# One basis product per group of sixteen tiles in the first gather stage, and TensorE signals given from drains

## The chip, the cores and the metric

The kernel runs on one core of a Trainium2 chip. The metric is the time of one execution on the device in microseconds (us), as the median of several runs. Beside it stands one profiled execution, from which every row below is read.

## The reference

Two graph layers on 6250 nodes of 128 features and 100000 edges, each followed by a residual and a layer norm. The first layer is the one that the change touches:

```
W_rel = einsum('rb,bdf->rdf', w_comp, weight)             # 32 relations, 8 basis matrices
seg   = etype * n_nodes + dst
agg   = segment_sum(h[src] * norm, seg, n_rels * n_nodes).reshape(32, n_nodes, 128)
node  = relu(einsum('rnd,rdf->nf', agg, W_rel) + h_bias + h @ loop_weight)
x     = layernorm(x + node)
```

The second layer looks up h[src] and h[dst] of every edge, applies two products with a batch norm and a relu behind each, sums by dst, divides by the count, adds h, and takes a relu, a residual and a layer norm again. The edges are sorted by dst.

## The kernel before

Edges are cut into tiles of 128 (`TILE`), four tiles to a chunk (`TPC`), four chunks to a group (`CPG`), so sixteen tiles to a group (`TPG`) and eight to a half (`TPP`). There are 49 groups (`NG`). The first gather stage runs over the groups; `by_pairs` writes the first two and the last group out and puts the others in a loop of two per turn. `h` is the parity of the group.

For each tile GpSimd (POOL) issues one indirect DMA that gathers 128 rows of x into `G` (line 641). `G` holds two groups; `take(pool, g_free)` (line 638) waits, once per chunk, until a chunk's place is free. The destinations of a tile lie in a window of 24 nodes (`TWIN`). The steps for a group are these.

VectorE (DVE) builds for every tile a scaled one-hot `soh` of 8 bases times 24 nodes (`scaled_hot`, line 1254). TensorE (PE) multiplies each gathered tile with it (`scaled_sums`, line 727, matmul on line 736) into PSUM banks 0 to 3, and the last matmul of each chunk gives `z_ready`. ScalarE (ACT) copies the chunk to `zs` (`copy_z`, line 981) and gives the chunk's place in `G` back. Then TensorE multiplies the copied sums with the eight basis matrices (`basis_product`, line 740, matmul on line 745) into bank 4 or 5, once for each half of a group: eight matmuls of 192 columns, which the trace records as sixteen. VectorE adds the result, tile by tile, into 24 columns of `ACC` at a node that it reads from `firsts` into registers (`firsts_of`, line 451; `add_tile`, line 1262, add on line 1265). The adds may overlap in `ACC`, so each waits for the one before through the semaphore `added`.

In the same pass TensorE turns 128 rows of x (line 772, into bank 7) and multiplies them with the loop weight (line 781), and VectorE adds that too (line 1322). Every second group, 24 small matmuls look up the coefficients of the next 32 tiles (`look_up_coef`, line 715, bank 4), and VectorE scales them (`scale_coef`, line 1234).

The order on TensorE for group g is: sums of its first half, basis product of the second half of group g-1, turning of x, sums of its second half, basis product of its own first half (with the coefficients ahead of it), loop product. On VectorE, `half(g, h, use, 0)` adds the second half of group g-1 and builds one-hots for group g+1, `half(g, h, use, 1)` adds the first half of group g and builds the rest. Behind the last group stand eight more adds (lines 1329 and 1330). Only then VectorE begins `residual0` (line 1354), from which the centred products (line 811), the two tables, the store of `btab`, and the second gather (line 655, waits on lines 648 and 649) follow one after the other.

The second gather stage already gives its chunk signals from a drain on TensorE (line 880).

Of the kernel before, what the change touches and what calls it, by code (L numbers as in the profile page):

```python
# [25 lines left out]
P = 128  # L26
# [8 lines left out]
D = 128  # L35
TILE = 128
# [37 lines left out]
def gnn_kernel(nc, x, src, dst, etype, norm, weight, w_comp, loop_w, h_bias,  # L74
# [34 lines left out]
    with ctx:  # L109
# [72 lines left out]
        BIG_N = 15 * 1024  # L182
# [27 lines left out]
        zs = part(2 * TPP * ZW).rearrange("p (s t k n) -> p s t k n", s=2, t=TPP, k=B)  # L210
# [471 lines left out]
        def _(pe):  # L682
# [32 lines left out]
            def look_up_coef():  # L715
                take(pe, rel_oh_ready)
                for b in range(TPR):
                    for a in range(3):
                        mm = pe.matmul(PS[:, 4, 2 * P + b * TPC * B:2 * P + (b + 1) * TPC * B], rel_oh[:, b * TILE:(b + 1) * TILE],
                                       wbd_p[:, a, :], start=(a == 0), stop=(a == 2), skip_group_check=True)  # L720
                return mm
# [5 lines left out]
            def scaled_sums(h, use, p, chunks=(0, 1), copied=True):  # L727
                if 0 in chunks:
                    take(pe, soh_ready)
                for c in chunks:  # L730
                    k = 2 * p + c
                    reached(pe, "pe", x_gathered[CPG * h + k], 16 * TPC * (use + 1))
                    if copied:
                        take(pe, z_copied)
                    for q in range(TPC):
                        mm = pe.matmul(PS[:, 2 * c + q // 2, (q % 2) * ZW:(q % 2 + 1) * ZW], G[:, h, TPC * k + q, :],  # L736
                                       soh[:, p, TPC * c + q, :, :].rearrange("p k n -> p (k n)"), start=True, stop=True)
                    mm.then_inc(z_ready, 1)

            def basis_product(p, coef_too):  # L740
                take(pe, seg_free)
                if coef_too:
                    look_up_coef()
                for b in range(B):
                    mm = pe.matmul(PS[:, 4 + p, 0:TPP * TWIN], basis[:, b, :], zs[:, p, :, b, :],  # L745
                                   start=(b == 0), stop=(b == B - 1), skip_group_check=True)
                mm.then_inc(seg_ready, 1)

            def add_messages(wide_tiles):
                def one(g, h, use):  # L750
# [17 lines left out]
                    if not (isinstance(g, int) and g == 0):  # L768
                        basis_product(1, False)
                    reached(pe, "pe", x_in[h], 16 * (use + 1))  # L770
                    take(pe, loop_done)
                    pe.transpose(PS[:, 7, 0:P], xn[:, h, 0:D], ident[:, :]).then_inc(xwT_ps, 1)
                    if last(g, NG):
                        scaled_sums(h, use, 1, (0,))
                        take(pe, z_copied)
                        basis_product(0, False)
                    else:
                        scaled_sums(h, use, 1)
                        basis_product(0, h == 0)
                    take(pe, xwT_ready)  # L780
                    pe.matmul(PS[:, 7, P:2 * P], loop_s[:, :], XT[:, bass.ds(g * TNODES, TNODES)], start=True, stop=True).then_inc(loop_ps, 1)
# [3 lines left out]
                basis_product(1, False)  # L785
# [175 lines left out]
        def _(act):  # L961
# [19 lines left out]
            def copy_z(g, h, use):  # L981
                for k in range(CPG):
                    p, c = k // 2, k % 2
# [4 lines left out]
                    act.activation(zs[:, p, TPC * c:TPC * (c + 1), :, :].rearrange("p (a q) k n -> p a (q k n)", a=2),  # L988
# [147 lines left out]
        def _(dve):  # L1136
# [97 lines left out]
            def scale_coef(c):  # L1234
                tiles = bass.ds(c * TPC * TPR, TPC * TPR)
                nrm = normT[:, tiles].rearrange("p (q b o) -> p q b o", q=TPC, o=1).to_broadcast([P, TPC, TPR, B])
                step(dve.tensor_tensor(coef[:, tiles, :].rearrange("p (q b) k -> p q b k", q=TPC),
                                       PS[:, 4, 2 * P:2 * P + TPC * TPR * B].rearrange("p (b q k) -> p q b k", b=TPR, q=TPC),
                                       nrm, ALU.mult))
# [22 lines left out]
            def add_tile(at, p, t):  # L1262
                acc = ACC[:, bass.ds(at, TWIN)]
                take(dve, added)
                dve.tensor_tensor(acc, acc, PS[:, 4 + p, t * TWIN:(t + 1) * TWIN], ALU.add).then_inc(added, 1)  # L1265

            def add_messages(wide_tiles):
# [21 lines left out]
                def half(g, h, use, p):  # L1289
                    first = isinstance(g, int) and g == 0 and p == 0  # L1290
                    before = TPG * g - TPP if p == 0 else TPG * g
# [3 lines left out]
                    if not first:  # L1295
                        starts = firsts_of(dve, before, TPP)
                        take(dve, seg_ready)
                        if more and h == 0 and p == 1:
                            scale_coef(use + 1)
                    if more:  # L1300
                        take(dve, soh_free)
                    for j in range(TPP):
                        if not first:
                            add_tile(starts[j], 1 - p, j)
                        if more:
                            scaled_hot(g + 1, p, j)
                    if not first:
# [4 lines left out]
                def one(g, h, use):  # L1312
# [5 lines left out]
                    if last(g, NG):  # L1318
                        last_starts.extend(firsts_of(dve, TPG * NG - TPP, TPP))
# [5 lines left out]
                    dve.sem_inc(added, 1)  # L1325
                    dve.sem_inc(loop_done, 1)
                last_starts = []
                by_pairs(dve, NG, one)
                take(dve, seg_ready)
                for t in range(TPP):  # L1330
                    add_tile(last_starts[t], 1, t)
# [15 lines left out]
            take(dve, seg_free)  # L1347
# [302 lines left out]
```

## Time and profile before

| | |
|---|---|
| median of 3 runs | 2634.54 us (2634.09 to 2635.66) |
| the profiled execution | 2634.43 us |
| its span, first to last instruction | 2632.6 us |
| first gather, first to last issue | 11.2 to 995.5 us |
| second gather, first to last issue | 1054.0 to 2031.4 us |
| busy shares over the span | PE 72%, POOL 60%, DVE 51%, ACT 24% |

The busy shares are means over stages that differ. POOL stands near seven tenths in every slice of both gather stages, and the gaps between its gathers are the time that issuing one takes. PE stands between 6 and 9 tenths there at a granted clock of 0.8 to 0.9 in the first gather stage and 0.5 in the second. A row of the profile gives a group of matmul records with its start and length; the ends of matmuls are modelled.

### The profile page before, as it was taken

The numbers are of one execution on the slowest core, as the hardware profiler recorded it, in microseconds if no ns is written. First come the engines' busy times: TensorE is split into PE (matmuls) and PEld (weight loads), VectorE is DVE, ScalarE is ACT, GpSimd is POOL, SyncE is SP. The second block draws the span as 40 slices with busy tenths as digits, with TensorE's granted clock in tenths as the row PEclk, the third lists the DMA queues.
The fourth block names the chain that finished last, engine by engine and source line by source line (L and its number), as shares of the span: only waits on it lengthen the run. The fifth ranks groups of instructions, "written<-read, shape, count | busy, mean of one in ns | idle before, by whom it ended". The sixth has DMA issues, their size and how long they took to land. (4 is left out here: it accounts for less than half of the span.)

```text
span 2632.6 us, 43559 instructions
## 1 busy us (share of the span) xinstructions
PE 1886.9 (72%) x10210; PEld 1453.2 (55%) x10211; DVE 1349.8 (51%) x3581; ACT 632.3 (24%) x1031; POOL 1592.5 (60%) x1718
## 2 busy tenths in 40 slices
PE   4767767676777666576666666666665998999995
PEld 3766666666666666343333333333333333999994
DVE  5543444344344443654444444444444777777775
ACT  3211111111111115311111111111111665444443
POOL 6777777777777771777777777777777000910003
PEclk9988898888888899655555555555555999999998
DMA  4222222222222222543333334334333886344442
GB/s 105 72 70 67 71 63 72 72 63 73 71 64 71 68 54 60 156 146 114 112 122 121 112 112 131 114 112 127 116 113 105 277 282 238 117 150 148 143 143 65
DMA packets 131549, 295.74 MB, mean 112 GB/s; under 512 B 35837, under 2 KB 78354, under 8 KB 119200
## 3 DMA queue, kind: packets, MB, share of 16 engines
q1 hardware_dynamic: 73200, 140.32, 16.7%
q0 software_dynamic: 50176, 102.86, 15.1%
q10 hardware_dynamic: 8112, 51.91, 5.0%
q14 instruction: 43, 0.35, 0.0%
q8 instruction: 18, 0.29, 0.0%
HBM read 231.77 MB, written 63.18 MB: 112 GB/s over the span
## 5 line engine op out<-in xcount | busy, mean ns | idle before, releaser
L655 POOL DMA_INDIRECT G<-btab,srcT x784 | 739.7, 943 | 296.2 <-issue 181.6
L641 POOL DMA_INDIRECT G<-in_x,srcT x784 | 746.6, 952 | 247.1 <-issue 181.3
L736 PE MATMUL PS<-BIG,G 128*128 128x192 f32 x1568 | 353.7, 378 | 276.7 <-PEq L56 276.4
L848 PE MATMUL PS<-ident,G 128*128 128x128 f32 x784 | 213.0, 427 | 356.6 <-PEq L56 356.6
L736 PEld LDWEIGHTS PS<-BIG,G 128*128 128x128 f32 x1568 | 296.0, 218 | 309.4 <-issue 308.8
L848 PEld LDWEIGHTS PS<-ident,G 128*128 128x128 f32 x784 | 140.2, 217 | 450.2 <-issue 450.2
L988 ACT ACTIVATE BIG<-PS 128x768 f32<-128x768 f32 x196 | 158.8, 810 | 791.7 <-ACTq L56 791.3
L745 PE MATMUL PS<-BIG 128*128 128x192 f32 x1568 | 327.1, 370 | 1.4 <-PEq L56 1.4
L1256 DVE SCALAR_TENSOR_TENSOR BIG<-PS,dst0T,BIG 128x192 f32<-128x192 f32 x784 | 322.7, 414 | 10.0 <-issue 5.1
L1408 DVE TENSOR_SCALAR ohT<-PS,node_col 80x512 bf16<-80x512 f32 x196 | 146.4, 747 | 339.0 <-DVEq L56 334.5
L1056 ACT ACTIVATE BIG<-PS 128x512 f32<-128x512 f32 x196 | 117.0, 597 | 845.5 <-ACTq L56 845.5
L745 PEld LDWEIGHTS PS<-BIG 128*128 128x128 f32 x1568 | 316.3, 226 | 1.6 <-issue 1.6
L1265 DVE TENSOR_TENSOR ACC<-ACC,PS 128x24 f32 x784 | 134.0, 171 | 331.5 <-DVEq L56 331.2
L853 PE MATMUL PS<-ohT,BIG 80*128 80x512 bf16 x588 | 291.4, 633 | 2.7 <-PEq L56 2.7
L920 PE MATMUL PS<-fc1sT,G 128*128 128x128 f32 x1568 | 216.4, 282 | 2.6 <-DVEq L1528 1.5
L1435 DVE BATCH_NORM_STATS2 stats<-BIG 128x6 f32<-128x512 f32 x192 | 131.2, 684 | 162.2 <-DVEq L56 159.9
L934 PE MATMUL PS<-BIG 128*128 128x80 f32 x1568 | 198.9, 270 | 0.0
L678 POOL TENSOR_SCALAR X<-X,ln_st,ln_r 128x128 f32<-128x128 f32 x24 | 20.2, 854 | 291.4 <-DVEq L1611 291.4
L920 PEld LDWEIGHTS PS<-fc1sT,G 128*128 128x128 f32 x1568 | 192.4, 194 | 3.1 <-DVEq L1528 1.8
L934 PEld LDWEIGHTS PS<-BIG 128*128 128x128 f32 x1568 | 190.6, 192 | 0.0
L1100 ACT ACTIVATE G<-BIG,small 128x512 f32<-128x512 f32 x188 | 137.8, 803 | 207.7 <-ACTq L56 207.7
L900 PE MATMUL PS<-G,fc1T 128*128 128x512 f32 x392 | 174.9, 602 | 12.2 <-PEq L56 11.3
(177 smaller groups left out, 1791.2 us busy)
## 6 DMA issues: line engine op xcount, KB each, us to landing
spill<-BIG ACTq DMA_DIRECT2D x49, 1024.0 KB
BIG<-spill SPq DMA_DIRECT2D x94, 512.0 KB, 5.4
BIG<-spill SPq DMA_DIRECT2D x47, 1024.0 KB, 4.9
G<-in_x,srcT POOLq DMA_INDIRECT x784
G<-btab,srcT POOLq DMA_INDIRECT x784
typ_i<-in_edge_type SPq DMA_DIRECT2D x97, 128.0 KB
BIG<-atab SPq DMA_DIRECT2D x196, 60.0 KB
atab<-BIG SPq DMA_DIRECT2D x12, 384.0 KB, 2.8
```

Source lines behind the costliest of these rows:

```text
L641: nc.gpsimd.indirect_dma_start(out=G[:, g % 2, t, :], out_offset=None, in_=x, in_offset=bass.IndirectOffsetOnAxis(ap=srcT[:, TPG * g + t:T ...
L655: nc.gpsimd.indirect_dma_start(out=G[:, g % 2, t, :], out_offset=None, in_=btab[:, :], in_offset=bass.IndirectOffsetOnAxis(ap=srcT[:, TPG ...
L736: mm = pe.matmul(PS[:, 2 * c + q // 2, (q % 2) * ZW:(q % 2 + 1) * ZW], G[:, h, TPC * k + q, :], soh[:, p, TPC * c + q, :, :].rearrange("p ...
L745: mm = pe.matmul(PS[:, 4 + p, 0:TPP * TWIN], basis[:, b, :], zs[:, p, :, b, :], start=(b == 0), stop=(b == B - 1), skip_group_check=True)
L848: pe.matmul(PS[:, 2 + k, q * TILE:(q + 1) * TILE], G[:, h, TPC * k + q, :], ident[:, :], start=(q == 0), stop=False, is_transpose=True, sk ...
L853: mm = pe.matmul(PS[:, 2 + k, :], aw[0:WIN, k, a, :], ohT[0:WIN, k % 2, :], start=False, stop=(a == 2), skip_group_check=True)
L900: pe.matmul(PS[:, CPG * h + k, :], fc1T[:, :], hot[:, h, k * CHUNK:(k + 1) * CHUNK], start=True, stop=True).then_inc(e2_ready, 1)
L920: mm = pe.matmul(PS[:, k, q * D:(q + 1) * D], hot[:, h, t * TILE:(t + 1) * TILE], fc1sT[:, :], start=True, stop=True)
L934: mm = pe.matmul(PS[:, 4 + k, 0:WIN], R2[:, k, q, :], oh3[:, k, q, :], start=(q == 0), stop=(q == TPC - 1))
L988: act.activation(zs[:, p, TPC * c:TPC * (c + 1), :, :].rearrange("p (a q) k n -> p a (q k n)", a=2), PS[:, 2 * c:2 * c + 2, 0:2 * ZW], ACT ...
L1256: ins = dve.scalar_tensor_tensor(out=soh[:, p, j, :, :], in0=over(steps0, B, TWIN), scalar=dst0T[:, bass.ds(t, 1)], in1=each(coefs[:, bass ...
L1408: dve.tensor_scalar(ohT[0:WIN, k % 2, :], PS[0:WIN, k % 2, :], node_col[0:WIN, 0:1], None, ALU.is_equal).then_inc(ohT_ready, 1)
```

## The change

`basis_product` now runs once per group, over sixteen tiles: eight matmuls of 384 columns in the place of two times eight of 192. It covers group g-1 and runs in group g, behind the sums of the first half, and writes bank 4 or 5 by the parity of the group. `zs` holds two whole groups (BIG grows from 15 to 18 times 1024 columns). The last group keeps two products of a half each. VectorE adds all sixteen tiles of group g-1 during group g: tiles 0 to 7 in `half` 0, tiles 8 to 15 in `half` 1, and gives `seg_free` once. Behind the last group stand sixteen adds in two halves, and the registers of each half are read right ahead of its wait. The signals `z_ready`, `xwT_ps`, `seg_ready` and `loop_ps` come from `pe.drain()` or a `sem_inc` behind one, no longer from a matmul. The coefficients are looked up into bank 7, behind the loop product, and scaled behind the loop add. One `take(dve, seg_free)` behind the stage goes.

```diff
-        BIG_N = 15 * 1024
+        BIG_N = 18 * 1024
-        zs = part(2 * TPP * ZW).rearrange("p (s t k n) -> p s t k n", s=2, t=TPP, k=B)
+        zs = part(2 * TPG * ZW).rearrange("p (s t k n) -> p s t k n", s=2, t=TPG, k=B)
...
-                    mm.then_inc(z_ready, 1)
-
-            def basis_product(p, coef_too):
+                    pe.drain().then_inc(z_ready, 1)
+
+            def basis_product(h, half=None):
+                tiles = slice(0, TPG) if half is None else slice(TPP * half, TPP * (half + 1))
+                bank = 4 + (1 - h if half == 1 else h)
                 take(pe, seg_free)
-                if coef_too:
-                    look_up_coef()
                 for b in range(B):
-                    mm = pe.matmul(PS[:, 4 + p, 0:TPP * TWIN], basis[:, b, :], zs[:, p, :, b, :],
+                    mm = pe.matmul(PS[:, bank, tiles.start * TWIN:tiles.stop * TWIN], basis[:, b, :], zs[:, h, tiles, b, :],
                                    start=(b == 0), stop=(b == B - 1), skip_group_check=True)
-                mm.then_inc(seg_ready, 1)
...
                     if not (isinstance(g, int) and g == 0):
-                        basis_product(1, False)
+                        basis_product(1 - h)
                     reached(pe, "pe", x_in[h], 16 * (use + 1))
                     take(pe, loop_done)
-                    pe.transpose(PS[:, 7, 0:P], xn[:, h, 0:D], ident[:, :]).then_inc(xwT_ps, 1)
+                    pe.transpose(PS[:, 7, 0:P], xn[:, h, 0:D], ident[:, :])
+                    pe.drain().then_inc(xwT_ps, 1)
+                    if not (isinstance(g, int) and g == 0):
+                        pe.sem_inc(seg_ready, 1)
                     if last(g, NG):
                         scaled_sums(h, use, 1, (0,))
                         take(pe, z_copied)
-                        basis_product(0, False)
+                        basis_product(h, 0)
+                        pe.drain().then_inc(seg_ready, 1)
                     else:
                         scaled_sums(h, use, 1)
-                        basis_product(0, h == 0)
                     take(pe, xwT_ready)
-                    pe.matmul(PS[:, 7, P:2 * P], loop_s[:, :], XT[:, bass.ds(g * TNODES, TNODES)], start=True, stop=True).then_inc(loop_ps, 1)
+                    pe.matmul(PS[:, 7, P:2 * P], loop_s[:, :], XT[:, bass.ds(g * TNODES, TNODES)], start=True, stop=True, skip_group_check=True)
+                    if h == 0 and not last(g, NG):
+                        look_up_coef()
+                    pe.drain().then_inc(loop_ps, 1)
                 by_pairs(pe, NG, one)
                 scaled_sums((NG - 1) % 2, NG // 2, 1, (1,), copied=False)
                 take(pe, z_copied, 2)
-                basis_product(1, False)
+                basis_product((NG - 1) % 2, 1)
+                pe.drain().then_inc(seg_ready, 1)
...
                 def half(g, h, use, p):
-                    first = isinstance(g, int) and g == 0 and p == 0
-                    before = TPG * g - TPP if p == 0 else TPG * g
+                    first = isinstance(g, int) and g == 0
...
                     if not first:
-                        starts = firsts_of(dve, before, TPP)
-                        take(dve, seg_ready)
-                        if more and h == 0 and p == 1:
-                            scale_coef(use + 1)
+                        starts = firsts_of(dve, TPG * g - TPG + TPP * p, TPP)
+                        if p == 0:
+                            take(dve, seg_ready)
...
                         if not first:
-                            add_tile(starts[j], 1 - p, j)
+                            add_tile(starts[j], 4 + 1 - h, TPP * p + j)
                         if more:
                             scaled_hot(g + 1, p, j)
-                    if not first:
+                    if not first and p == 1:
                         take(dve, added)
                         dve.sem_inc(added, 1)
                         dve.sem_inc(seg_free, 1)
...
-                    if last(g, NG):
-                        last_starts.extend(firsts_of(dve, TPG * NG - TPP, TPP))
                     take(dve, loop_ps)
...
+                    if h == 0 and not last(g, NG):
+                        scale_coef(use + 1)
                     dve.sem_inc(loop_done, 1)
-                last_starts = []
                 by_pairs(dve, NG, one)
-                take(dve, seg_ready)
-                for t in range(TPP):
-                    add_tile(last_starts[t], 1, t)
+                for p in range(2):
+                    starts = firsts_of(dve, TPG * (NG - 1) + TPP * p, TPP)
+                    take(dve, seg_ready)
+                    for j in range(TPP):
+                        add_tile(starts[j], 4 + (NG - 1 + p) % 2, TPP * p + j)
...
             take(dve, added)
-            take(dve, seg_free)
```

## Rows read from the trace of the kernel before

**Rows 1.** The two gather lines: durations of one in ns, first and last start.

```profile
L641 POOL DMA_INDIRECT G<-in_x,srcT x784: 940/944/1951, 11.2 to 995.5; - x196
...
L655 POOL DMA_INDIRECT G<-btab,srcT x784: 940/944/953, 1054.0 to 2031.4; - x196
```

**Rows 2.** Waits of POOL from 300 to 500 us: total, times, longest.

```profile
POOL G L641 <- POOLq L56: 12.2, 40, 0.3
```

**Rows 3.** Stretches of 20 us: busy of PE, PEld, DVE, ACT, POOL; clock; DMA.

```profile
50.00:70.00 20.00, 19.46 (x133) 18.70 (x132) 11.12 (x43) 6.82 (x10) 15.12 (x17) 1.00 0.35 88
...
440.00:460.00 20.00, 14.84 (x83) 14.29 (x79) 8.24 (x34) 3.57 (x6) 15.12 (x17) 0.84 0.22 56
460.00:480.00 20.00, 14.56 (x91) 13.84 (x90) 8.56 (x34) 3.86 (x6) 15.12 (x17) 0.84 0.32 81
...
1100.00:1120.00 20.00, 16.23 (x67) 8.46 (x64) 11.46 (x22) 2.98 (x5) 15.10 (x16) 0.50 0.45 151
```

**Rows 4.** Timeline of PE at the last group: start, length, instruction, [idle before].

```profile
983.28 1.54 PE L736 MATMUL PS<-BIG,G 128*128 128x192 f32 x8 [0.61 <-PEq L56]
988.34 2.90 PE L736 MATMUL PS<-BIG,G 128*128 128x192 f32 x8 [3.52 <-PEq L56]
991.03 4.15 PE L745 MATMUL PS<-BIG 128*128 128x192 f32 x16
995.02 0.27 PE L772 MATMUL PS<-ident,xn 128*128 128x128 f32 x1
...
996.43 2.76 PE L745 MATMUL PS<-BIG 128*128 128x192 f32 x16
999.03 0.38 PE L781 MATMUL PS<-X,loop_s 128*128 128x128 f32 x2
...
1002.65 2.84 PE L745 MATMUL PS<-BIG 128*128 128x192 f32 x16 [1.36 <-PEq L56]
```

**Rows 5.** Timeline of DVE at the last group and behind it.

```profile
995.54 0.18 DVE L1265 TENSOR_TENSOR ACC<-ACC,PS 128x24 f32 x1 [8.22 <-DVEq L56]
...
998.40 0.18 DVE L1265 TENSOR_TENSOR ACC<-ACC,PS 128x24 f32 x1 [0.23 <-DVEq L56]
999.85 0.18 DVE L1265 TENSOR_TENSOR ACC<-ACC,PS 128x24 f32 x1 [1.27 <-DVEq L56]
...
1002.29 0.18 DVE L1265 TENSOR_TENSOR ACC<-ACC,PS 128x24 f32 x1 [0.23 <-DVEq L56]
1003.08 0.18 DVE L1265 TENSOR_TENSOR ACC<-ACC,PS 128x24 f32 x1 [0.60 <-DVEq L56]
1004.45 0.35 DVE L1322 SCALAR_TENSOR_TENSOR ACC<-PS,bn_in,ACC 128x128 f32<-128x128 f32 x1 [1.19 <-DVEq L56]
1005.84 0.18 DVE L1265 TENSOR_TENSOR ACC<-ACC,PS 128x24 f32 x1 [1.03 <-DVEq L56]
...
1008.68 0.18 DVE L1265 TENSOR_TENSOR ACC<-ACC,PS 128x24 f32 x1 [0.23 <-DVEq L56]
1009.32 1.89 DVE L1354 SCALAR_TENSOR_TENSOR ACC<-ACC,X 128x512 f32<-128x512 f32 x3 [0.45 <-DVEq L56]
```

**Rows 6.** Timeline of DVE early in the stage, where adds and one-hots alternate.

```profile
64.04 0.35 DVE L1322 SCALAR_TENSOR_TENSOR ACC<-PS,bn_in,ACC 128x128 f32<-128x128 f32 x1 [0.23 <-DVEq L56]
65.77 0.18 DVE L1265 TENSOR_TENSOR ACC<-ACC,PS 128x24 f32 x1 [1.38 <-DVEq L56]
...
68.68 0.17 DVE L1265 TENSOR_TENSOR ACC<-ACC,PS 128x24 f32 x1
```

**Rows 7.** Timeline of PE in the second gather stage, around one drain.

```profile
1104.39 0.60 PE L837 MATMUL PS<-BIG,onesb 2*128 2x512 bf16 x1
1105.67 1.08 PE L848 MATMUL PS<-ident,G 128*128 128x128 f32 x4 [0.68 <-PEq L56]
```

**Rows 8.** Timeline of POOL: the last gather of x, the first of btab.

```profile
995.48 0.94 POOL L641 DMA_INDIRECT G<-in_x,srcT  x1 [0.30 <-issue]
1053.96 0.94 POOL L655 DMA_INDIRECT G<-btab,srcT  x1 [57.54 <-DMA btab<-bst]
```

More of the change, by code:

```diff
@@ L718, in look_up_coef @@
                     for a in range(3):
-                        mm = pe.matmul(PS[:, 4, 2 * P + b * TPC * B:2 * P + (b + 1) * TPC * B], rel_oh[:, b * TILE:(b + 1) * TILE],
+                        mm = pe.matmul(PS[:, 7, 2 * P + b * TPC * B:2 * P + (b + 1) * TPC * B], rel_oh[:, b * TILE:(b + 1) * TILE],
                                        wbd_p[:, a, :], start=(a == 0), stop=(a == 2), skip_group_check=True)
@@ L982, in copy_z @@
                 for k in range(CPG):
-                    p, c = k // 2, k % 2
+                    c = k % 2
                     take(act, z_ready)
@@ L987, in copy_z @@
                         act.sem_inc(soh_free, 1)
-                    act.activation(zs[:, p, TPC * c:TPC * (c + 1), :, :].rearrange("p (a q) k n -> p a (q k n)", a=2),
+                    act.activation(zs[:, h, TPC * k:TPC * (k + 1), :, :].rearrange("p (a q) k n -> p a (q k n)", a=2),
                                    PS[:, 2 * c:2 * c + 2, 0:2 * ZW], ACT.Copy).then_inc(z_copied, 1)
@@ L1237, in scale_coef @@
                 step(dve.tensor_tensor(coef[:, tiles, :].rearrange("p (q b) k -> p q b k", q=TPC),
-                                       PS[:, 4, 2 * P:2 * P + TPC * TPR * B].rearrange("p (b q k) -> p q b k", b=TPR, q=TPC),
+                                       PS[:, 7, 2 * P:2 * P + TPC * TPR * B].rearrange("p (b q k) -> p q b k", b=TPR, q=TPC),
                                        nrm, ALU.mult))
@@ L1260, in scaled_hot, with add_tile @@
                     ins.then_inc(soh_ready, 1)
-            def add_tile(at, p, t):
+            def add_tile(at, bank, t):
                 acc = ACC[:, bass.ds(at, TWIN)]
                 take(dve, added)
-                dve.tensor_tensor(acc, acc, PS[:, 4 + p, t * TWIN:(t + 1) * TWIN], ALU.add).then_inc(added, 1)
+                dve.tensor_tensor(acc, acc, PS[:, bank, t * TWIN:(t + 1) * TWIN], ALU.add).then_inc(added, 1)
             def add_messages(wide_tiles):
```

## The prediction

> **What bounds the kernel now.** I read the two gather lines first. Both run 784 gathers at a median of 944 ns, from 11.2 to 995.5 us and from 1054.0 to 2031.4 us [rows 1]. Divided by the 783 steps that is 1.257 us for one gather in the first stage and 1.248 us in the second, so issuing gathers sets the pace of both. The waits of POOL come next: from 300 to 500 us all the waits on `g_free` are 40 of at most 0.3 us [rows 2], which is the gap that every gather has before it. POOL never stands for a place in `G`. The second stage already signals from drains and keeps the same pace, so a drain does not make a gather faster. The stretches of 20 us come third: TensorE is busy 14.84 and 14.56 us of 20 at a clock of 0.84 [rows 3]. It has some 5 us to spare per group, and `G` lets it fall behind by most of a second group (20 us) before POOL feels it.
>
> The place where other engines do set the time is the end of the stage. The last gather starts at 995.48 us and the first of the second stage at 1053.96, released by the store of `btab` [rows 8]. Between them everything is one chain that begins when the last add on VectorE is over, with line 1354 at 1009.32 [rows 5]. Whatever moves that start moves the rest of the kernel with it, since the second stage is paced by POOL again. So the change is worth what it does to two things: the time TensorE needs per group, which is hidden, and the last adds, which are not.
>
> **The change part by part, inside the stage.**
>
> The basis product. Sixteen records of 192 columns take 2.60 us from start to start at the upper clock level (996.43 to 999.03) [rows 4], twice per group 5.2 us. With 384 columns the moving part doubles and the number halves, 5.2 us again; fewer weight loads can save at most a few tenths, which are hidden. I take nothing.
>
> The drains. Six per group: four for the chunks, one behind the turning, one behind the loop product. Before, the next work starts without a gap: the turning starts at 995.02 and the next product at 996.43 right behind its forerunner [rows 4]. In the second stage a drain leaves 0.68 us before the next product [rows 7]. Between 0 and 0.68 us each, six cost 0 to 4.1 us of TensorE per group; I take 0.68, since that is the same instruction. The work that hides it is the idle time of 5.2 to 5.4 us per 20 [rows 3]. If that cover were gone, each further microsecond per group would cost 49 us less the slack in `G`.
>
> The Trainium skill, "PSUM — Partial Sum Buffer", section "Engine vs sequencer instructions", speaks against this part: it says to attach the signal to the instruction that produces the data, and that a drain waits for the engine to go fully idle. The trace agrees as to the idling (0.68 us); by that rule the change pays 4.1 us per group of TensorE's time, by the rows it is covered.
>
> VectorE inside the stage. The waiting `take(seg_ready)` now stands ahead of eight adds and, with them, of the one-hots for the first half of group g+1, so the product of sixteen tiles stands in a ring: basis product, turning and drain, eight pairs of add and one-hot, two chunks of sums. Eight pairs take 65.77 to 68.68 for seven and 0.5 for the last, 3.4 us [rows 6]. The ring is 5.2 + 1.0 + 0.4 + 3.4 + 2 x (1.54 + 0.68) = 14.4 us at the upper level, under the 19.96 us that sixteen gathers take (16 x 1.2475, the second stage's pace). Hidden. The later coefficients (0.75 us at most, every second group) and the loop signal behind them have no reader until the next group. The moved bank and the larger buffer cost nothing; no DMA is moved past another on SP or POOL.
>
> So I leave the last gather at 995.5 us.
>
> **The change at the end of the stage.** Two terms.
>
> When the first add of the last group can start. The second chunk's sums start with its gather at 988.34, 2.90 us long at the lower level (1.54 at the upper) [rows 4]. TensorE was idle for 3.52 us before them; after the change it is idle there as long or longer, so I keep the 2.90 us, to 991.24. A drain: 991.9. The old product, started at 991.03, took 3.99 us to the turning at 995.02 where 2.60 would do at the upper level and 5.2 at the lower; x/5.2 + (3.99 - x)/2.60 = 1 gives x = 2.8, so the level rose near 993.8. The new product of 5.2 us does 1.9/10.4 = 0.18 of itself until then and the rest in 4.25 us, to 998.05. Turning 0.27, drain, signal and start on VectorE some 0.4: 998.7 in the place of 995.54, that is +3.2 us. Bounds: +0.2 (all at the upper level, 988.34 + 1.54 + 0.68 + 5.2 = 995.8 and no cost for the drains behind), +4.5 (level rising a microsecond or two later).
>
> How long VectorE takes from there. Before, 24 adds, the loop add and two blocks of eight register reads took 995.54 to 1008.86, 13.3 us [rows 5]. After, there are 32 adds, because both halves of group 47 and both of group 48 now lie behind a product made in the last group, and three blocks. Eight more adds at 0.41 (995.54 to 998.40 for seven) are +3.3. A block costs about 1.0: from an add at 998.40 to the next at 999.85 are 1.45 us, less the plain step of 0.41. Another such block is +1.0; its bounds are 0 (reads wholly beside the add before) and 1.45. The block ahead of the loop add goes elsewhere: 1003.08 to 1004.45 becomes some 0.6, -0.8; the step behind the loop add, 1.39 from its start (of which part was a wait for TensorE's product of 1002.65), becomes the 1.73 of 64.04 to 65.77, which has a block in it [rows 4 to 6], +0.3. The step between the halves of group 47 loses two signals, -0.4. Sum +3.4, to 16.7 us. One add in the old chain came 0.4 late (1002.29 to 1003.08); I leave it in.
>
> The last product cannot be late in this: it waits for `seg_free`, given behind the sixteenth add, near 1006, and needs 2.84 us and a drain, to 1009.5, while VectorE wants it near 1011.5. At the lower level it would need 5.2 and come about level.
>
> The `take` that goes saves under 0.2 us; I take 0.1. Sum: 3.2 + 3.4 - 0.1 = +6.5 us. The profiled execution took 2634.43 us, 0.11 under the median, so 2634.4 + 6.5 = 2640.9 us, +0.25%. By the bounds (-3.0 to +1.3 for the start, -1.5 to +1.2 for blocks and late adds) the mechanism alone gives 2636.4 to 2643.5.
>
> **The rivals.**
>
> The same mechanism at its short end. The rise of the level comes early and the register reads go beside the adds: +2 to +5 us, 2636.5 to 2639.5. For it: the level differs from group to group (1.54 and 2.90 in neighbouring rows [rows 4]). Against it: the gap ahead of 988.34 only grows.
>
> TensorE binds the very end. The last product stands behind `seg_free`, starts after an idle time at the lower level, and VectorE waits for it: 1 to 3 us on top, 2642 to 2645. Against it: 2 us of margin at the upper level.
>
> TensorE becomes the bound of the whole stage, slower by far. If its clock stays at the lower level, a group needs 4 x 2.90 + 10.4 + 0.3 + 2 x 0.4 + 6 x 0.68 = 27.2 us, over the 19.96 of the gathers, which is the point from which it decides. 49 groups from 48 us on end near 1380 us, +375 us, about 3010 us. For it: in the second stage, with drains, the granted clock is 0.50 although TensorE is busy 16.23 of 20 us. Against it: in this stage it was granted 1.00 when it was saturated from 50 to 70 us [rows 3], and the product without a drain in it is now longer.
>
> The Trainium skill, "TensorE: Matmul & The Clock Gate", section "Part 1: The HAM clock gate", says that throttled is the default and activity releases it; six forced idle moments per group speak for this rival by that rule, one unbroken product of 5.2 us against it.
>
> The change gains. The first stage's pace is 0.009 us per gather behind the second's, 783 of which are 7 us. If the drains took that away, 2634 us would come out with the longer end, and less if the end were hidden too. Against it: the excess shows in the gathers themselves (1951 ns for the longest [rows 1]), not in waits.
>
> **How the numbers follow.** Forecast 0.55, its short end 0.22, TensorE at the end 0.13, TensorE in the whole stage 0.05, a gain or no effect 0.05. A measurement of this kernel can tell some 0.2% from no change, which is 5.3 us or 2639.8. Of the forecast's 0.55 about four fifths lie above that, with the two slow rivals 0.61 slower; the short end, the rest of the forecast and half of the last case are 0.36 the same; 0.03 faster. The likeliest time is 2640.9; the range 2636 to 2645 holds the first three cases.
>
> **What would show it.** Right: the last gather of x still starts at 995 to 996 us; line 1354 starts at 1015 to 1016; the first add of the last group at 998 to 999, and 32 adds with three larger gaps behind it; the second gather begins near 1060 and all later stages keep their lengths; waits on `g_free` stay at 0.3 us. Wrong: waits of POOL over 0.3 us in the first stage, a granted clock near 0.5 there, a last gather before 990 us, or a start of line 1354 before 1012.

## The result, and the profile after

| | before | after |
|---|---|---|
| median of 8 runs | 2634.41 us | 2641.10 us (2638.22 to 2644.92) |
| ratio, 95% interval | | 1.0027 (1.0018 to 1.0036) |
| the profiled execution | 2634.43 us | 2641.62 us |
| its span | 2632.6 us | 2639.2 us |

The forecast was 2640.9 us with a range of 2636 to 2645. The changed kernel is slower by 6.7 us by the medians, more than the 0.2% that can be told from no change at the middle of its interval and just under it at the lower end. One of the eight runs of before was disturbed (5411.95 us); the ratio leaves it out, and the median without it is 2634.28 us.

The two gather lines come first, as in [rows 1]: durations of one in ns, first and last start.

```profile
L641 POOL DMA_INDIRECT G<-in_x,srcT x784: 940/944/1537, 11.0 to 995.8; - x196
...
L655 POOL DMA_INDIRECT G<-btab,srcT x784: 940/944/954, 1058.6 to 2036.0; - x196
```

The last gather of x starts at 995.8 where it was 995.5. The first of btab starts at 1058.6, 4.6 us late, and its stage is as long as before (977.4 us). The first gather stage itself has neither won nor lost, as the waits of POOL from 400 to 600 us say too (total, times, longest), against [rows 2]:

```profile
POOL G L641 <- POOLq L56: 11.9, 39, 0.3
```

There is one exception, near the start of the stage, where a gather has 0.96 us before it:

```profile
54.71 0.94 POOL L641 DMA_INDIRECT G<-in_x,srcT  x1 [0.96 <-POOLq L56]
```

The next view is the stretch from 60 to 980 us in one piece: its length, busy time of PE, PEld, DVE, ACT and POOL, the clock, and DMA's share and GB/s. First before, then after.

```profile
60.00:980.00 920.00, 653.50 (x3681) 617.41 (x3680) 394.44 (x1597) 159.43 (x234) 696.29 (x735) 0.86 0.26 68
```

```profile
60.00:980.00 920.00, 649.31 (x2970) 460.50 (x2970) 396.93 (x1578) 159.73 (x235) 696.31 (x735) 0.90 0.26 69
```

TensorE issues 711 records fewer in it and is busy 4.2 us less, which is as good as nothing: the same columns pass. The granted clock rose from 0.86 to 0.90. POOL's time is the same to 0.02 us.

What is lost lies between the last gather and line 1359, the `residual0` that was line 1354 before. These are the rows of TensorE there, to be laid beside [rows 4]: start, length, instruction, idle time before.

```profile
984.21 1.54 PE L736 MATMUL PS<-BIG,G 128*128 128x192 f32 x8 [0.77 <-PEq L56]
...
988.65 1.54 PE L736 MATMUL PS<-BIG,G 128*128 128x192 f32 x8 [2.90 <-PEq L56]
990.42 5.40 PE L746 MATMUL PS<-BIG 128*128 128x384 f32 x16 [0.23 <-PEq L56]
...
995.65 0.27 PE L772 MATMUL PS<-ident,xn 128*128 128x128 f32 x1
...
1005.25 2.84 PE L746 MATMUL PS<-BIG 128*128 128x192 f32 x16 [1.40 <-PEq L56]
```

The product of sixteen tiles starts 0.6 us earlier than the old product of eight did (990.42 for 991.03), and takes 5.40 us. The turning, behind which `seg_ready` is given, starts at 995.65 and not at 995.02. VectorE's first add comes 0.5 us behind the turning's end, as its rows show, against [rows 5]:

```profile
996.46 0.18 DVE L1272 TENSOR_TENSOR ACC<-ACC,PS 128x24 f32 x1 [8.51 <-DVEq L56]
...
999.31 0.18 DVE L1272 TENSOR_TENSOR ACC<-ACC,PS 128x24 f32 x1 [0.23 <-DVEq L56]
1000.18 0.18 DVE L1272 TENSOR_TENSOR ACC<-ACC,PS 128x24 f32 x1 [0.69 <-DVEq L56]
...
1003.03 0.18 DVE L1272 TENSOR_TENSOR ACC<-ACC,PS 128x24 f32 x1 [0.23 <-DVEq L56]
1003.78 0.35 DVE L1325 SCALAR_TENSOR_TENSOR ACC<-PS,bn_in,ACC 128x128 f32<-128x128 f32 x1 [0.56 <-DVEq L56]
1005.40 0.18 DVE L1272 TENSOR_TENSOR ACC<-ACC,PS 128x24 f32 x1 [1.26 <-DVEq L56]
...
1008.25 0.18 DVE L1272 TENSOR_TENSOR ACC<-ACC,PS 128x24 f32 x1 [0.23 <-DVEq L56]
1009.22 0.18 DVE L1272 TENSOR_TENSOR ACC<-ACC,PS 128x24 f32 x1 [0.79 <-DVEq L56]
...
1012.08 0.18 DVE L1272 TENSOR_TENSOR ACC<-ACC,PS 128x24 f32 x1 [0.23 <-DVEq L56]
1012.98 1.90 DVE L1359 SCALAR_TENSOR_TENSOR ACC<-ACC,X 128x512 f32<-128x512 f32 x3 [0.72 <-DVEq L56]
```

There are 32 adds in four blocks of eight, with three larger gaps between them and the loop add in the middle one. From the first add to the end of the last it takes 15.8 us (996.46 to 1012.26), where [rows 5] took 13.3. `residual0` starts at 1012.98, 3.66 us late.

So the +6.6 us between the two spans are made up of: +0.35 the last gather, +3.3 from there to `residual0`, +0.9 from `residual0` to the second gather, and +2.0 behind the last gather of btab. The change touches nothing in the last two pieces. Whether they are its work, the experiments had to say.

### The profile page after: what moved, and what is told of

It reads as the page before. It is cut to its first block and busy times, and to the rows that moved or that the text cites. A ratio compares the mean times of both kernels' runs of the same rounds, so it can differ in the third digit from the quotient of the medians.

```text
span 2639.2 us, 42123 instructions
## 1 busy us (share of the span) xinstructions
PE 1883.1 (71%) x9442; PEld 1290.3 (49%) x9443; DVE 1353.2 (51%) x3581; ACT 632.4 (24%) x1031; POOL 1592.1 (60%) x1718
## 3 DMA queue, kind: packets, MB, share of 16 engines
q1 hardware_dynamic: 73200, 140.32, 16.7%
## 5 line engine op out<-in xcount | busy, mean ns | idle before, releaser
L736 PE MATMUL PS<-BIG,G 128*128 128x192 f32 x1568 | 347.3, 371 | 258.3 <-PEq L56 256.8
L736 PEld LDWEIGHTS PS<-BIG,G 128*128 128x128 f32 x1568 | 285.8, 212 | 314.6 <-issue 314.6
L746 PE MATMUL PS<-BIG 128*128 128x384 f32 (+1 forms) x800 | 286.4, 514 | 12.9 <-PEq L56 12.9
L746 PEld LDWEIGHTS PS<-BIG 128*128 128x128 f32 x800 | 158.9, 206 | 130.8 <-issue 50.0
L941 PEld LDWEIGHTS PS<-BIG 128*128 128x128 f32 x1568 | 190.7, 192 | 0.2 <-issue 0.2
```

The source lines that it names most:

```text
L746: mm = pe.matmul(PS[:, bank, tiles.start * TWIN:tiles.stop * TWIN], basis[:, b, :], zs[:, h, tiles, b, :], start=(b == 0), stop=(b == B - ...
L941: mm = pe.matmul(PS[:, 4 + k, 0:WIN], R2[:, k, q, :], oh3[:, k, q, :], start=(q == 0), stop=(q == TPC - 1))
```

## The experiments

My theory was that of the prediction: the chain behind the last gather is longer, because the last group's first product has sixteen tiles and because eight more adds lie behind it, and all the rest is hidden. The rivals were that the drains cost the time (49 groups with up to six of them), and that the time is lost in the later stages in another way. All ratios are to the kernel before on the same chip, with their 95% intervals.

**The changed kernel again**, unaltered, for the scatter of the trace and of the times.

> The changed kernel once more, unaltered, to see which of its differences repeat. Theory tail (the end of the first stage is longer by VectorE's adds): line 1359 again starts 3 to 7 us later than line 1354 of before (1009.32), depending on the clock level at the last group, and the start of the second gather with it. Theory later stages (something outside the first stage costs the rest): the first profile lost 4.6 us up to the second gather and 2.0 us behind it; if that is more than scatter of one execution, the last gather of btab to the end of the span takes again about 2 us more than the 601.2 us of before.

Median of 11 runs 2640.52 us, ratio 1.0021 (1.0012 to 1.0030). In its trace the same place looks like this, first on TensorE and then on VectorE:

```profile
987.91 2.90 PE L736 MATMUL PS<-BIG,G 128*128 128x192 f32 x8 [2.65 <-PEq L56]
991.03 6.70 PE L746 MATMUL PS<-BIG 128*128 128x384 f32 x16 [0.23 <-PEq L56]
...
998.38 0.18 DVE L1272 TENSOR_TENSOR ACC<-ACC,PS 128x24 f32 x1 [13.65 <-DVEq L56]
...
1014.89 1.90 DVE L1359 SCALAR_TENSOR_TENSOR ACC<-ACC,X 128x512 f32<-128x512 f32 x3 [0.72 <-DVEq L56]
```

Here the sums of the second chunk ran at the lower level (2.90 us, not 1.54), and the product began there (6.70, not 5.40). The first add comes at 998.38, 1.9 us later than in the first trace. VectorE's chain is 15.8 us again, and `residual0` is 5.6 us late instead of 3.66. The stretch from `residual0` to the second gather is 45.5 us (45.6 in the first trace), and from the first product of line 900 (of the kernel before), the stage after the gather, to that of line 934, one later, it is 192.3 us where the first trace had 197.0 and before 195.1. So the end of the first stage is late in both traces, by an amount that depends on the level of the clock in a few microseconds, and what lies behind the second gather scatters by more than 2 us from one execution to the next.

**The kernel before again**, unaltered, as the measure of what counts as no difference.

> The kernel before, unaltered, as a second look at its own scatter. Theory scatter (what lies behind the start of the second gather differs from one execution to the next): its stretch from the first product of line 900 to the first of line 934, 195.1 us in the first profile and 192.3 to 197.0 in the others so far, moves by a microsecond or more again, and the ratio is 1.000 within its interval. Rival later stages: 195.1 us again within 0.3 us, and the changed kernel's 197.0 was its own.

Median 2634.18 us, ratio 1.0002 (0.9993 to 1.0011). Its stretch from `residual0` to the second gather is 45.8 us, not 44.6 as in the first trace of the same code, which is the shortest of all ten traces (45.2 to 46.5 in the others). So the +0.9 there is scatter too. It came with the first products behind `residual0`, whose 48 records took 7.22 us in one execution of this code and 8.27 in the other.

**The changed kernel with its signals given by matmuls again.** Without drains, with everything else; `seg_ready` then comes from the product itself, ahead of the turning.

```diff
-                    pe.drain().then_inc(z_ready, 1)
+                    mm.then_inc(z_ready, 1)
...
                                    start=(b == 0), stop=(b == B - 1), skip_group_check=True)
+                mm.then_inc(seg_ready, 1)
...
-                    pe.transpose(PS[:, 7, 0:P], xn[:, h, 0:D], ident[:, :])
-                    pe.drain().then_inc(xwT_ps, 1)
-                    if not (isinstance(g, int) and g == 0):
-                        pe.sem_inc(seg_ready, 1)
+                    pe.transpose(PS[:, 7, 0:P], xn[:, h, 0:D], ident[:, :]).then_inc(xwT_ps, 1)
...
-                        look_up_coef()
-                    pe.drain().then_inc(loop_ps, 1)
+                        mm = look_up_coef()
+                    mm.then_inc(loop_ps, 1)
```

> The changed kernel with all its signals of the first stage given by matmuls again, none by a drain. Theory tail: drains lie beside idle TensorE time, so the last gather stays within 0.5 us of 995.8; the first add of the last group comes up to 0.7 us earlier (one drain and one signal less), and the time is that of the changed kernel within 1 us. Rival drains: they cost 4 us of TensorE per group, and without them 3 us or more come back.

Median 2639.26 us, ratio 1.0014 (1.0005 to 1.0023). By the means of the runs it is 1.1 us under the changed kernel on the same chip, and the intervals overlap. `residual0` starts at 1013.21 us, between the two traces of the changed kernel. The product and `residual0` in its trace:

```profile
990.85 5.50 PE L746 MATMUL PS<-BIG 128*128 128x384 f32 x16
...
1013.21 1.90 DVE L1355 SCALAR_TENSOR_TENSOR ACC<-ACC,X 128x512 f32<-128x512 f32 x3 [0.72 <-DVEq L56]
```

The merged product without any drain keeps most of the loss, so in the changed kernel the drains cost about 1 us or nothing.

**The kernel before with drains alone**, in the same four places, run twice.

```diff
-                    mm.then_inc(z_ready, 1)
+                    pe.drain().then_inc(z_ready, 1)
...
-                mm.then_inc(seg_ready, 1)
+                pe.drain().then_inc(seg_ready, 1)
...
-                    pe.transpose(PS[:, 7, 0:P], xn[:, h, 0:D], ident[:, :]).then_inc(xwT_ps, 1)
+                    pe.transpose(PS[:, 7, 0:P], xn[:, h, 0:D], ident[:, :])
+                    pe.drain().then_inc(xwT_ps, 1)
...
-                    pe.matmul(PS[:, 7, P:2 * P], loop_s[:, :], XT[:, bass.ds(g * TNODES, TNODES)], start=True, stop=True).then_inc(loop_ps, 1)
+                    pe.matmul(PS[:, 7, P:2 * P], loop_s[:, :], XT[:, bass.ds(g * TNODES, TNODES)], start=True, stop=True)
+                    pe.drain().then_inc(loop_ps, 1)
```

> The kernel before with its signals of the first stage given by drains, nothing else. Theory tail: within 1 us of the kernel before, 2634 to 2636 us; the last gather stays at 995 to 996, line 1354 starts at 1009 to 1010.5. Rival drains: slower by 3 us or more, or the granted clock of the stage falls to near 0.5.

> The kernel before with its signals of the first stage from drains, once more. Its first look was 4.0 us slower in the median, with a gather of 947 ns in the median in the place of 944, so that both gather stages took 2 to 4 us more, and an end of the first stage 1.5 us longer (from the last gather to line 1356 15.3 us in the place of 13.8). Theory scatter: the 947 ns belonged to that execution; now 944 again, the end of the stage again 1 to 2 us longer, and the time 1 to 3 us over the kernel before. Rival drains: 947 ns again, last gather again near 998.7.

Medians 2638.47 and 2639.56 us, ratios 1.0016 (1.0007 to 1.0025) and 1.0018 (1.0009 to 1.0027). This missed what I expected, within 1 us the first time and 1 to 3 us the second: drains alone cost 4.4 and 4.9 us by the means, against about 1 us or nothing in the changed kernel. The second trace, gathers first, then TensorE, then VectorE:

```profile
L641 POOL DMA_INDIRECT G<-in_x,srcT x784: 940/944/1541, 10.9 to 997.3; - x196
```

```profile
1003.30 1.54 PE L736 MATMUL PS<-BIG,G 128*128 128x192 f32 x8 [0.23 <-issue]
...
1002.74 0.18 DVE L1267 TENSOR_TENSOR ACC<-ACC,PS 128x24 f32 x1 [2.90 <-DVEq L56]
...
1009.42 0.18 DVE L1267 TENSOR_TENSOR ACC<-ACC,PS 128x24 f32 x1 [1.74 <-DVEq L56]
...
1012.90 1.89 DVE L1356 SCALAR_TENSOR_TENSOR ACC<-ACC,X 128x512 f32<-128x512 f32 x3 [0.45 <-DVEq L56]
```

The loss has two parts. At the end of the stage VectorE waits 2.90 and 1.74 us for products that in [rows 5] were nearly there (1.27 and 1.03 us ahead of the same adds). In the second trace of before these gaps are 1.27 and 1.86 us, so it is the first of them that has grown. In this kernel the last group's work on TensorE is one serial row with a drain behind each piece, and its last sums start at 1003.30. The distance from the last gather to `residual0` is 15.6 us (15.3 in the other trace) where before had 13.8 and 13.5: 1.5 to 2.1 us. In the changed kernel VectorE has 32 adds to do at that time, and TensorE's drains lie beside them. The other part is the last gather, 1.9 us late (3.2 in the other trace), and it is no wait: the gathers themselves are longer where they meet one operation of VectorE, which the last section takes up.

**The changed kernel with the sixteen-tile product of the last group moved ahead.** Only in the last group: it stands between the sums of the first and the second chunk, so it need not wait for the second chunk's gather. Its bank and its sums in `zs` are ready there. Its signal comes from a drain of its own and no longer waits for the turning.

```diff
-                    scaled_sums(h, use, 0)
-                    if not (isinstance(g, int) and g == 0):
+                    early = last(g, NG)
+                    if early:
+                        scaled_sums(h, use, 0, (0,))
+                        take(pe, z_copied)
+                        basis_product(1 - h)
+                        pe.drain().then_inc(seg_ready, 1)
+                        scaled_sums(h, use, 0, (1,), copied=False)
+                    else:
+                        scaled_sums(h, use, 0)
+                    if not (isinstance(g, int) and g == 0) and not early:
                         basis_product(1 - h)
...
-                    if not (isinstance(g, int) and g == 0):
+                    if not (isinstance(g, int) and g == 0) and not early:
                         pe.sem_inc(seg_ready, 1)
```

> The changed kernel, where in the last group alone the product of group 47 runs ahead of the group's second chunk (TensorE was idle there from 985.8 to 988.6), with a drain and a signal of its own. Theory tail: the sixteen adds of group 47 start near 992 in the place of 996.5, the last ones then wait for the last product, line 1359 starts at 1009.5 to 1010.5 in the place of 1012.98, and the time falls by 2.5 to 3.5 us against the changed kernel. Rival later stages: the time stays, since the end of the first stage is not where the loss is.

Median 2635.52 us, ratio 1.0002 (0.9993 to 1.0012): 5.0 us under the unaltered changed kernel on the same chip, more than the 2.5 to 3.5 that I expected, and not to be told from before. Its rows, TensorE and then VectorE:

```profile
985.92 5.40 PE L746 MATMUL PS<-BIG 128*128 128x384 f32 x16 [0.42 <-PEq L56]
...
1003.08 2.84 PE L746 MATMUL PS<-BIG 128*128 128x192 f32 x16 [1.40 <-PEq L56]
...
991.70 0.18 DVE L1280 TENSOR_TENSOR ACC<-ACC,PS 128x24 f32 x1 [4.40 <-DVEq L56]
...
1006.27 0.18 DVE L1280 TENSOR_TENSOR ACC<-ACC,PS 128x24 f32 x1 [1.56 <-DVEq L56]
...
1010.03 1.90 DVE L1367 SCALAR_TENSOR_TENSOR ACC<-ACC,X 128x512 f32<-128x512 f32 x3 [0.72 <-DVEq L56]
```

The first add starts at 991.70 us and the 32 adds are no longer what is late: VectorE now waits for the last product (1.56 us at 1006.27). `residual0` is 13.8 us behind the last gather, as before the change. One product in one of 49 groups, moved by 4.5 us, gives back nearly all that the change cost. This is the run that tells the theory from the rivals: the other 48 groups, their drains and all later stages are those of the changed kernel.

**The kernel before with eight more adds** behind its last ones, into columns of `ACC` that nothing reads. They have the changed kernel's extra length at the end, and nothing else of it.

```diff
                 for t in range(TPP):
                     add_tile(last_starts[t], 1, t)
+                firsts_of(dve, TPG * NG - TPP, TPP)
+                for t in range(TPP):
+                    add_tile((NW + 2) * TNODES, 1, t)
```

> The kernel before with eight more adds behind the last ones, with a read of eight registers ahead of them, into columns of the sums that nothing reads. Nothing else differs, so this is the price of the adds by itself. Theory tail: 8 x 0.41 = 3.3 us for the adds and 0.5 to 1.0 for the reads; line 1354 starts at 1013 to 1013.7 in the place of 1009.32 and the time rises by 3.5 to 4.5 us. Rival later stages: VectorE's adds at the end are covered by something else, and the time rises by less than 1.5 us.

Median 2637.72 us, ratio 1.0013 (1.0004 to 1.0022). Its rows on VectorE:

```profile
1005.84 0.18 DVE L1265 TENSOR_TENSOR ACC<-ACC,PS 128x24 f32 x1 [1.22 <-DVEq L56]
...
1008.69 2.78 DVE L1265 TENSOR_TENSOR ACC<-ACC,PS 128x24 f32 x9 [0.23 <-DVEq L56]
1011.92 1.89 DVE L1357 SCALAR_TENSOR_TENSOR ACC<-ACC,X 128x512 f32<-128x512 f32 x3 [0.45 <-DVEq L56]
```

Its first and last adds of the old kind stand where [rows 5] has them, and the nine in one row (the last old one and eight new) take 2.78 us. `residual0` is at 1011.92, 2.6 us late and not 3.7 or more as I expected, and the times say +3.7 by their means. Adds at a fixed place follow one another every 0.33 us, not 0.41 as behind a register, and the read of the eight registers doesn't show beside them. So the size per add was lower than I expected in this trace, and the mechanism holds: eight small adds there, and nothing else, cost over half of what the change costs.

**A shorter end.** If the theory holds, the merged product without the longer end should not lose, and with fewer adds behind the last product it may gain. This kernel has the signals from matmuls, the early product of the last group, and the last group's own sixteen tiles split as twelve and four, so only four adds stand behind the last product.

```diff
+LAST_TILES = TPG - TPC
...
-                tiles = slice(0, TPG) if half is None else slice(TPP * half, TPP * (half + 1))
+                tiles = slice(0, TPG) if half is None else (slice(0, LAST_TILES), slice(LAST_TILES, TPG))[half]
...
-                scaled_sums((NG - 1) % 2, NG // 2, 1, (1,), copied=False)
                 take(pe, z_copied, 2)
+                basis_product((NG - 1) % 2, 0)
+                scaled_sums((NG - 1) % 2, NG // 2, 1, (1,), copied=False)
+                take(pe, z_copied)
                 basis_product((NG - 1) % 2, 1)
...
-                    starts = firsts_of(dve, TPG * (NG - 1) + TPP * p, TPP)
+                    t0, n = ((0, LAST_TILES), (LAST_TILES, TPC))[p]
+                    starts = firsts_of(dve, TPG * (NG - 1) + t0, n)
```

> One product per group as in the changed kernel, but signals from matmuls, the product of group 47 early in the last group, and the last group's own products over its first three chunks and over the last chunk alone, so that four adds in the place of eight stand behind the last product. Theory tail: the last product starts near 1002.7, four adds end near 1007.3 and the next step starts near 1008, some 1 us ahead of the kernel before: 2633 to 2634.5 us, which may not be told from it. Rival: product and adds of twelve tiles take as long as the last chunk's gather, copy and product, and the time is that of e4, 2635.5 us.

Median 2633.30 us, ratio 0.9998 (0.9989 to 1.0007). The end of the stage, TensorE and VectorE:

```profile
1003.38 2.00 PE L747 MATMUL PS<-BIG 128*128 128x96 f32 x16 [1.38 <-PEq L57]
...
1006.55 0.18 DVE L1275 TENSOR_TENSOR ACC<-ACC,PS 128x24 f32 x1 [0.54 <-DVEq L57]
...
1008.67 1.89 DVE L1363 SCALAR_TENSOR_TENSOR ACC<-ACC,X 128x512 f32<-128x512 f32 x3 [0.72 <-DVEq L57]
```

`residual0` is at 1008.67 us, 13.1 behind the last gather (13.8 and 13.5 in the two traces of before). By the ratios it is 6 to 8 us under the changed kernel and 4 us under the merged kernel without drains, and it can't be told from the kernel before. The merged product is worth nothing that these times can tell, which is what a product hidden behind the gathers should be worth.

## Why the prediction was right, and where its terms were off

**The stage is paced by its gathers, and nothing in it counts.** Right. The last gather is at 995.8 us (995.2 in the second trace), and TensorE's busy time in the stage changed by 4 us of 650. One of my signs of being wrong did come, a wait of POOL over 0.3 us: 0.96 us at 54.71, and 0.40 at 53.98 in the second trace. It comes once in each of these traces, near the start of the stage, and cost 0.7 us at most.

**The start of the last group's adds, forecast at 998.7 us.** It was 996.46 in one trace and 998.38 in the other. The sum held for the second, in which the sums before the product took the 2.90 us that I kept from [rows 4]. By the forecast's own working its product, 6.54 us from start to start (991.03 to 997.57), puts the rise of the level at 993.7, where I had 993.8. In the first trace the sums took 1.54, the lower bound of the term, and the product 5.2. My reason for keeping 2.90 did not hold: I said that TensorE's idle time ahead of these sums would be 3.52 us or longer, and it was 2.90 us in the first trace and 2.65 in the second, which had the slower sums. I took the level from one execution, and it differs between executions; what decides it no run shows. The drain behind the sums was taken at 0.68 us from the second stage [rows 7], where two further signals stand behind the drain (line 880); the gap ahead of the product is 0.23 us in both traces. For the price of a drain ahead of a product the other bound was nearer.

The Trainium skill, "PSUM — Partial Sum Buffer", section "Engine vs sequencer instructions", says to attach the signal to the producing instruction, as a matter of correctness, and that a drain waits until the engine is fully idle. It gives no price in time. Here drains alone cost 4.4 and 4.9 us in the kernel before, of which 1.5 to 2.1 are the end of the stage. In the changed kernel, where other work covers them, their removal gave 1.1 us, which the measurement doesn't settle.

**VectorE's chain, forecast at 16.7 us.** It took 15.8 in both traces. The eight more adds cost 0.41 each, as forecast. What was mis-sized is the block of eight register reads, taken at 1.0 us: the steps from block to block are 0.87 (999.31 to 1000.18) and 0.97 (1008.25 to 1009.22), less 0.41 for the plain step, 0.46 and 0.56 us. The 1.45 of [rows 5] that I read as one block held another wait as well: that add, at 999.85, stands 0.66 us behind the modelled end of TensorE's product of 996.43 (2.76 us long), and in the second trace of before the same add stands 0.67 us behind the end of the same product. The other miss is the add that came 0.4 us late in the old chain, which I left in; no trace with the changed code on VectorE has it. The loop add to the next add was put at 1.73 and took 1.62.

**The last step.** I expected 0.1 us less there for the `take` that goes. The gap ahead of `residual0` grew from 0.45 to 0.72 us. It is 0.72 in all five traces with the changed code on VectorE and 0.45 in all five with the old code. What these 0.27 us are no trace shows; that is open.

**The sum.** Forecast +6.5 us at `residual0`, measured +3.7 and +5.6; so its start, forecast at 1015 to 1016, was early in both traces (1012.98 and 1014.89). Start of the second gather forecast near 1060, measured 1058.55 and 1060.4. That the time for the whole came out within 0.2 us of the forecast is luck. The first execution lost 0.9 and 2.0 us more in stretches that the change does not touch, and the second won 2.3 us behind the last gather of btab. The times of the two sets give +6.7 and +6.1 us by their medians, the two traces +3.7 and +5.6 at the end of the stage. Between 1 and 2 us of the mean loss isn't assigned, and two traces can't say whether it is scatter. (The upper end of the mechanism's bounds adds up to 2643.4 us, not 2643.5.)

**The rivals.** The same mechanism at its short end (+2 to +5 us) is what the first trace shows at `residual0`; the forecast itself is nearer to the second. I held against it that the idle time ahead of 988.34 only grows, and it shrank. TensorE did not bind the very end: its last product was over at 1008.1 us, and VectorE took it at 1009.22 behind its own adds. The clock did not fall in the stage but rose, to 0.90 in the first trace and 0.91 in the second. The gain, gathers at the second stage's pace, did not come: the last one is where it was. The price of the drains in a kernel where they are not covered was not among my rivals, and it should have been: its part at the end of the stage is the same sum with a shorter VectorE. Its other part, the longer gathers, no sum of mine had.

## What to carry to other kernels

Where a stage is paced by one queue, an edit to another engine is worth what it does to the chain behind the last item of that queue, so price an edit at the last turn of its loop first: one product in one of 49 groups was 5 us of the 6. Work that is put off by a turn to make larger pieces comes due all at once behind the last turn; write that turn out and start its piece as soon as its inputs are there. And cover is a property of the pair: at the end of the stage the same drains cost 1.5 to 2.1 us where TensorE's last group was the longest chain, and about 1 us or nothing where VectorE's was.

## What the runs showed of the hardware that was not expected

**Drains raised the granted clock.** From 60 to 980 us, the changed kernel without drains and then the kernel before with drains alone (columns as above):

```profile
60.00:980.00 920.00, 666.33 (x2929) 506.49 (x2928) 392.98 (x1573) 158.21 (x232) 696.62 (x734) 0.83 0.24 68
```

```profile
60.00:980.00 920.00, 643.67 (x3688) 547.24 (x3686) 393.78 (x1598) 159.49 (x234) 696.91 (x733) 0.94 0.26 68
```

The order is 0.83 (merged, no drains), 0.86 (before), 0.90 (merged, with drains) and 0.94 (drains alone). The other traces repeat it: 0.84 for the merged kernel with the shorter end and no drains, 0.85 and 0.86 for the old kernel without them, 0.91 and 0.90 for the merged one with them, 0.94 for the other run of drains alone. The rival that I drew from the Trainium skill, "TensorE: Matmul & The Clock Gate", section "Part 1: The HAM clock gate", had forced idle moments lower it, by the rule that throttled is the default and activity releases it. The granted clock went the other way each time that drains were put in. Why is not shown, and the second stage, with a drain per chunk, still has 0.50 [rows 3].

**A gather grows where it meets one operation of VectorE.** Line 1230 (1232 with drains) makes the one-hot of types from integers, 23 times in this stage from 60 us on. First before, two meetings, then the kernel with drains alone; the gather's length is the second number of the POOL rows:

```profile
108.01 0.99 DVE L1230 TENSOR_SCALAR BIG<-typ_i,rel_col 128x1024 bf16<-128x1024 int32 x1 [0.93 <-DVEq L56]
108.79 1.02 POOL L641 DMA_INDIRECT G<-in_x,srcT  x1 [0.30 <-issue]
...
749.28 0.78 DVE L1230 TENSOR_SCALAR BIG<-typ_i,rel_col 128x1024 bf16<-128x1024 int32 x1 [0.88 <-DVEq L56]
749.84 1.03 POOL L641 DMA_INDIRECT G<-in_x,srcT  x1 [0.30 <-issue]
```

```profile
750.83 0.75 DVE L1232 TENSOR_SCALAR BIG<-typ_i,rel_col 128x1024 bf16<-128x1024 int32 x1 [0.88 <-DVEq L56]
751.03 1.37 POOL L641 DMA_INDIRECT G<-in_x,srcT  x1 [0.30 <-issue]
```

A gather that starts while the operation runs grows by the rest of it less 0.12 to 0.14 us: at 751.03 the operation had 0.55 us to go, and the gather took 0.94 + 0.43. Where a gather starts ahead of its end by 0.21, it grows by 0.08. So it is in 166 of the 169 such meetings of all ten traces; in the other three the gather started 0.10 us or less behind the operation and did not grow. Where the operation begins inside a gather, its place decides who pays. Up to 0.46 us behind the gather's start the gather does (by up to 0.38 us, and the operation keeps its 0.75); from there to 0.71 the operation does (up to 0.99 or 1.00 us), and later that gather doesn't pay, but the next one may. Summed over the gathers that touch the 23 operations, the excess over 0.94 us is 3.1 and 3.5 us in the two traces of before, 3.8 and 3.5 in the changed kernel, and 5.8 and 6.3 with drains alone. In the kernel with drains alone 7 and 11 of the 23 operations begin in the gap between two gathers, in which they start first and the gather pays; before it is none and one. The larger excess is 2 to 3 us of what it lost; its last gather is 3.2 and 1.9 us late in the two traces, and in the first of these the median gather took 947 ns and not 944 besides. Drains are not needed for it: the merged kernel without them has 8 such starts and 4.6 us, though its last gather, at 995.4, is not late, since the other gathers were 2 ns shorter in the mean. The Trainium skill, "SBUF — State Buffer", section "Who interferes with whom", says that VectorE and GpSimd share a pair of ports, and that the first to come holds it for a whole instruction while VectorE runs in a mode that takes both of its ports. The lengths agree in part: either the one waits or the other, but neither for all of the other's length (0.12 us less than the rest of the operation; 0.71 us of a gather's 0.94). Whether this operation runs in such a mode no run here tried.
